# One VectorE instruction for the row maxima of both row halves, four of seven banks for VectorE, and new urgencies

**Profiler page.** One profiled execution on the slowest core, in us unless ns is written; L12 is line 12 of the kernel. 1 busy time (PEld: TensorE's weight loads), 2 busy tenths in 40 slices (PEclk: granted clock), 3 DMA queues, 4 the chain that ended last, 5 costly groups with the idle time before them and its releaser, 6 DMA issues. The chain is left out here.

```text
span 577.9 us, 15518 instructions; the slowest of 8 cores (571.5 to 577.9 us)
## 1 busy us (share of the span) xinstructions
PE 491.4 (85%) x5812; PEld 267.1 (46%) x5812; DVE 444.9 (77%) x1194; ACT 391.2 (68%) x688; POOL 184.2 (32%) x429
## 2 busy tenths in 40 slices
PE   1446888899999998999899989999999668998987
PEld 0233344353454444535345445444354444555887
DVE  6727898979987968997997898999974658973531
ACT  1221673678789687868788789777689535668873
POOL 0153331606344354443452363514227400020000
PEclk9856697999999999899999999999999986999998
DMA  7497503001340312220160052221000221100000
GB/s 174 122 217 196 139 3 89 2 2 38 103 102 2 99 44 54 86 70 1 38 188 17 3 139 56 78 58 39 2 3 1 82 61 45 28 3 3 1 6 5
DMA packets 33086, 34.68 MB, mean 60 GB/s; under 512 B 8125, under 2 KB 27366, under 8 KB 32598
## 3 DMA queue, kind: packets, MB, share of 16 engines
q1 hardware_dynamic: 33014, 33.71, 22.5%
HBM read 23.20 MB, written 10.29 MB: 58 GB/s over the span
## 5 line engine op out<-in xcount | busy, mean ns | idle before, releaser
L1367 DVE TENSOR_REDUCE top<-banks 128x1 f32<-128x512 f32 (+2 forms) x496 | 284.2, 627 | 23.2 <-PE banks L1342 15.7
L1454 ACT ACTIVATE probs<-banks 128x512 f32<-128x512 f32 (+4 forms) x403 | 249.9, 684 | 74.3 <-PE banks L1423 43.6
L1482 PE MATMUL bank_pv<-probs,values 128*18 128x256 f32 (+2 forms) x2304 | 148.8, 353 | 2.3 <-POOL probs L1461 1.9
L1461 POOL TENSOR_SCALAR_AFFINE_SELECT probs<-probs 128x512 f32<-128x512 f32 x96 | 60.8, 638 | 177.0 <-ACT probs L1454 176.8
L1335 PE MATMUL banks<-k_first,q_stack 56*128 56x512 f16 (+3 forms) x416 | 72.4, 367 | 12.2 <-DVE top L1367 6.8
L1423 PE MATMUL banks<-q_stack,k_first 58*128 58x256 f16 (+3 forms) x704 | 70.6, 277 | 11.7 <-DMA q_stack<-neg_top 5.0
L1482 PEld LDWEIGHTS bank_pv<-probs,values 128*18 128x18 f32 x2304 | 50.2, 97 | 48.2 <-issue 27.0
L1335 PEld LDWEIGHTS banks<-k_first,q_stack 56*128 56x128 f16 x416 | 19.6, 95 | 61.6 <-issue 24.9
L1423 PEld LDWEIGHTS banks<-q_stack,k_first 58*128 58x128 f16 x704 | 25.8, 95 | 47.1 <-ACT probs L1454 15.0
L1164 POOL TENSOR_TENSOR split_q<-work,split_q 128x256 f16<-128x256 f32 (+2 forms) x20 | 15.7, 784 | 68.3 <-ACT split_q L1127 68.2
L1342 PE MATMUL banks<-ident,mask_b 64*128 64x64 bf16 (+1 forms) x576 | 36.4, 204 | 0.0
(11 more groups left out here) (158 smaller groups left out, 694.8 us busy)
## 6 DMA issues: line engine op xcount, KB each, us to landing
we<-in_we SPq DMA_DIRECT2D x9, 512.0 KB, 3.6
q_scratch<-split_q SPq DMA_DIRECT2D x11, 256.0 KB, 2.7
q_stack<-q_scratch SPq DMA_DIRECT2D x12, 224.0 KB
k_scratch<-split_k SPq DMA_DIRECT2D x8, 256.0 KB, 2.8
w<-in_wd SPq DMA_DIRECT2D x8, 256.0 KB, 5.3
k_scratch<-split_k SPq DMA_DIRECT2D x16, 128.0 KB, 2.0
q_stack<-q_scratch SPq DMA_DIRECT2D x4, 448.0 KB
k_first<-k_scratch SPq DMA_DIRECT2D x6, 256.0 KB
```

The costliest lines, as they stand in the source:

```text
L1367: nc.vector.reduce_max(dst[:, half * HM + heads[0]:half * HM + heads[0] + len(heads), qt], bank_of("max", q, i)[:, 0:len(heads) * n].rearr ...
L1454: last = nc.scalar.activation(dst, src, ACT.Exp, scale=exp_scale)
L1461: nc.gpsimd.affine_select(out=tile, in_=tile, compare_op=ALU.is_ge, fill=0.0, base=0, pattern=[[0, G], [1, P]], channel_multiplier=-1).the ...
L1482: last = nc.tensor.matmul(bank_pv[r % len(bank_pv)][32 * g:32 * g + 2 * V_COLS, first + lo:first + hi], values[:, par, x, s // 2 * G + g, ...
```

**Old kernel.**

| | before |
|---|---|
| median of 3 runs (lowest to highest) | 580.39 us (578.93 to 617.37) |
| the profiled execution | 579.78 us |
| its span on the slowest core | 577.9 us |
| busy PE / DVE / ACT / POOL | 491.4 / 444.9 / 391.2 / 184.2 us |
| row maxima on DVE (L1367) | 496 instructions, 284.2 us |

**Computes.**

```python
rel = jnp.einsum('bhqd,ld->bhql', q + u[None, :, None, :], r)
scores = (scores + _rel_shift(rel, S, S)) * HEAD_DIM ** (-0.5)
scores = jnp.where(mask[None, None], NEG, scores)
p = jax.nn.softmax(scores, axis=-1)
ctx = jnp.einsum('bhqk,bhkd->bhqd', p, v).transpose(0, 2, 1, 3).reshape(B, S, D_MODEL)
```

**Patch.** The two halves of a `max` item become one item: one semaphore count after both banks are full, one `reduce_max` over both banks where they are neighbours, two where they aren't, and both banks come free together. The planner prefers neighbouring banks for `max` as it did for `score`. VectorE may hold four unread banks (three before). In the planner's costs, transfers and loads are counted somewhat differently, and `SOONER` has new numbers. The masked maxima of the last layer stay two instructions (with one count).

```diff
-            items += [(i, k0, n, half, list(range(m, m + per))) for m in range(0, HM, per) for half in range(HALVES)]
+            items += [(i, k0, n, list(range(m, m + per))) for m in range(0, HM, per)]
...
-MOST = {"act": 4, "dve": 3}
+MOST = {"act": 4, "dve": 4}
...
     def lag(self, other):
         if self.name[0] in TRANSFERS:
-            return 30 if other.name[0] in TRANSFERS and other.name[0] != "load" and self.name[0] != "shift" \
-                else LANDING.get(self.name[0], 1500)
+            in_turn = other.name[0] in TRANSFERS and (self.name[0], other.name[0]) not in (("store", "load"), ("shift", "shift"))
+            return 30 if in_turn else LANDING.get(self.name[0], 1500)
...
-        add("dve", ("max", q, i), 152 + 1.04 * columns * len(heads) + 170 * masked + 245 * merges, last and ("dve", last),
+        add("dve", ("max", q, i), 152 + HALVES * 1.04 * columns * len(heads) + 412 * masked + 245 * merges, last and ("dve", last),
...
-        if stage.name[0] == "score":
+        if stage.banks == HALVES:
             side = min(((b, b + 1) for b in range(BANKS - 1)), key=lambda pair: max(map(freed_at, pair)))
             if max(map(freed_at, side)) <= max([at, *map(freed_at, free)]) + APART:
                 return side
...
-            for half in range(HALVES):
-                mm[half].then_inc(dve_ready, 1)
+            mm.then_inc(dve_ready, 1)
...
         def dve_max(dve, q, i):
...
-                got, g = bank_of("max", q, i), half * HM + heads[0]
-                nc.vector.tensor_tensor_reduce(got[:, 0:n], got[:, 0:n], mask_own[:, slot_of(k), 0:n], 1.0, NEG, ALU.add,
-                                               ALU.max, dst[:, g, qt:qt + 1]).then_inc(dve_took, 1)
+                for half, got in enumerate(halves_of("max", q, i)):
+                    last = nc.vector.tensor_tensor_reduce(got[:, 0:n], got[:, 0:n], mask_own[:, slot_of(k), 0:n], 1.0,
+                                                          NEG, ALU.add, ALU.max,
+                                                          dst[:, half * HM + heads[0], qt:qt + 1])
+            elif high == low + 1:
+                last = nc.vector.reduce_max(of_heads(dst[:, :, qt], heads),
+                                            in_heads(banks[:, low:high + 1, :], heads, n), AX.X)
             else:
-                plain_max(q, i, dst)
+                for half, b in enumerate((low, high)):
+                    last = nc.vector.reduce_max(of_heads(dst[:, :, qt], heads)[:, half:half + 1],
+                                                in_heads(banks[:, b:b + 1, :], heads, n), AX.X)
+            last.then_inc(dve_took, 1)
...
-        def plain_max(q, i, dst):
-            qt, k0, n, half, heads = max_items(QUADS[q][0])[i]
-            nc.vector.reduce_max(dst[:, half * HM + heads[0]:half * HM + heads[0] + len(heads), qt],
-                                 bank_of("max", q, i)[:, 0:len(heads) * n].rearrange("p (g n) -> p g n", n=n), AX.X)\
-              .then_inc(dve_took, 1)
+        def of_heads(column, heads):
+
+            column = column.rearrange("p (h m) -> p h m", m=HM)
+            return column[:, :, heads[0]:heads[0] + len(heads)]
+
+        def in_heads(part, heads, n):
+
+            return part[:, :, 0:len(heads) * n].rearrange("p h (m n) -> p h m n", n=n)
```

More of the change, by code:

```diff
@@ L272 @@
 SLACK = {"pe": 300, "act": 200, "dve": 300, "pool": 300, "sp": 300}
[L276 to L280, removed]
[3 rows of a table removed]
[L284 to L287, removed]
+SOONER = {("act", "a"): 2230, ("act", "b2"): -5688, ("act", "copy"): -1686, ("act", "d"): -28866,
+          ("act", "exp"): -4786, ("act", "gates"): -9275, ("act", "gelu"): 6425, ("act", "high"): -4033,
+          ("act", "score"): -2400, ("act", "up"): -13956, ("dve", "a"): -992, ("dve", "choose"): 1486,
+          ("dve", "context"): 2552, ("dve", "d"): -1751, ("dve", "down"): 2053, ("dve", "input"): -3892,
+          ("dve", "logits"): 1729, ("dve", "low"): -1534, ("dve", "max"): -119, ("dve", "x"): -4638,
[3 rows of a table added]
+          ("pool", "d"): -3537, ("pool", "mask"): 1763, ("sp", "first"): 2153, ("sp", "late"): -11492,
+          ("sp", "load"): 2273, ("sp", "rot"): 22890, ("sp", "shift"): 12631, ("sp", "store"): 5572,
+          ("sp", "table"): 2577, ("sp", "wa"): -2143, ("sp", "wd"): -10389, ("sp", "we"): -3532}
 class Stage:
@@ L298, in readers @@
     def readers(self):
[L300 to L303, removed]
+        return [(self.bank, self.name)] if self.bank else []
     def lag(self, other):
         if self.name[0] in TRANSFERS:
-            return 30 if other.name[0] in TRANSFERS and other.name[0] != "load" and self.name[0] != "shift" \
-                else LANDING.get(self.name[0], 1500)
+            in_turn = other.name[0] in TRANSFERS and (self.name[0], other.name[0]) not in (("store", "load"), ("shift", "shift"))
+            return 30 if in_turn else LANDING.get(self.name[0], 1500)
         if self.engine == other.engine:
@@ L395, in ring_time @@
         keys = K_SLOTS * len(block_tiles(name[1])) * P if name[0] == "load" or name[2] == "k" else 0
-        return (slots + keys) * (1.42 if name[0] == "load" else 1.1) / (1 + (name[0] == "load" and in_haste(name[1])))
+        return (slots + keys) * (1.42 if name[0] == "load" else 1.1) \
+            * ((HH - HM if name[2] else HM) / HH if name[0] == "load" and in_haste(name[1]) else 1)
     return {"shift": 50, "we": 1500, "wd": 2500, "wa": 1000, "late": 4500, "rot": 1500}.get(name[0], 0)
@@ L461, in quad_stages @@
     items, n, a = max_items(k), n_tiles(k), proj_of(k)
-    for i, (qt, k0, columns, half, heads) in enumerate(items):
+    for i, (qt, k0, columns, heads) in enumerate(items):
         last = ("max", q, i - 1) if i else q and ("max", q - 1, len(max_items(QUADS[q - 1][0])) - 1)
[L464 to L468, removed]
+        diag = not is_own(k) and k0 + columns == (tiles_of(k)[qt] + 1) * P
+        add("pe", ("max", q, i), in_rows(len(heads) * columns) + 10 + diag * (10 + in_rows(P * len(heads))),
+            i == 0 and ("sp", load_of(k, s)), q == i == 0 and ("sp", ("table",)), last and ("pe", last),
+            bank="dve", shape="rows")
         masked, merges = is_own(k) and k0 == HALF * slot_of(k), two_chunks(k) and i == len(items) - 1
-        add("dve", ("max", q, i), 152 + 1.04 * columns * len(heads) + 170 * masked + 245 * merges, last and ("dve", last),
+        add("dve", ("max", q, i), 152 + HALVES * 1.04 * columns * len(heads) + 412 * masked + 245 * merges, last and ("dve", last),
             i == 0 and q >= 2 and ("dve", ("top", q - 2)))
@@ L661, in plan @@
                 stage.held = [*stage.held, holder[b]]
-                stages[stage.bank, stage.name].ns += TWO_PARTS * (stage.name[0] == "score" and half and b != stage.at[0] + 1)
-                holder[b] = fills[stage.bank][half - stage.banks if stage.name[0] == "max" else -1]
+                stages[stage.bank, stage.name].ns += TWO_PARTS * (half and b != stage.at[0] + 1)
+                holder[b] = fills[stage.bank][-1]
         if stage.data:
@@ L684 @@
     _bank = BANK_OF.get(_name)
-    if _name[0] == "max":
-        DVE_NO[_name], DVE_NO[(*_name[:2], _name[2] + 1)] = len(DVE_NO), len(DVE_NO) + 1
-    elif _bank == "dve":
+    if _bank == "dve":
         DVE_NO[_name] = len(DVE_NO)
@@ L906, in bank_of @@
         def bank_of(*use):
-            if use in BANKS_AT:
-                return banks[:, BANKS_AT[use][0], :]
-            return banks[:, BANKS_AT[(*use[:2], use[2] - 1)][1], :]
+            return banks[:, BANKS_AT[use][0], :]
         def halves_of(*use):
@@ L1312, in pe_max @@
             k, s = QUADS[q]
-            qt, k0, n, half, heads = max_items(k)[i]
-            par, outs = layer_of(k) % 2, [bank_of("max", q, i + half) for half in range(HALVES)]
+            qt, k0, n, heads = max_items(k)[i]
+            par, outs = layer_of(k) % 2, halves_of("max", q, i)
             if q == 0 and i == 0:
@@ L1326, in pe_max @@
             diag = not is_own(k) and k0 + n == (tiles_of(k)[qt] + 1) * P
-            mm = [None, None]
             for at, m in enumerate(heads):
@@ L1334, in pe_max @@
                         lo, hi, cols = key_runs(rows_, s, m, k0, n, par)[r]
-                        mm[half] = nc.tensor.matmul(outs[half][:, at * n + lo:at * n + hi], q_stack[rows_, q0:q0 + P],
-                                                    cols, start=at == r == 0,
-                                                    stop=at == len(heads) - 1 and r == runs - 1 and not diag)
+                        mm = nc.tensor.matmul(outs[half][:, at * n + lo:at * n + hi], q_stack[rows_, q0:q0 + P],
+                                              cols, start=at == r == 0,
+                                              stop=at == len(heads) - 1 and r == runs - 1 and not diag)
             for j in range(2 * diag):
@@ L1341, in pe_max @@
```

(22 more changed lines are left out.)

**Estimate beforehand.** The prediction took TensorE to bound the attention layers, with VectorE close behind. From 580.4 us it took off 6.5 us of TensorE's waits for maxima and about 0.5 more, giving 573.5 us, between 562 and 585 us.

**Outcome.** Change in run time: +2.6%.

The change made the kernel slower: 594.3 us (median of 4 runs, 593.4 to 597.0) against 579.7 us, a ratio of 1.026 with a 95% interval of 1.022 to 1.031. The predicted range ended at 585 us. Some executions of any of these kernels are slow ones by chance (one of the four of the kernel before took 617.4 us); the medians include them, the ratios leave them out.

The account below looks back on a forecast made before the run.

Parts of the forecast that it names:

- VectorE's saving: In the row maxima, a merged instruction saves about 80 ns per pair, 15 to 20 us of VectorE's work in all.
- What of it reaches the end: Most of VectorE's saving does not, TensorE being fuller; TensorE's waits for maxima, 6.5 us, mostly do, and about 0.5 more.
- The fourth bank as the remedy for TensorE's waits: A second pair fills while VectorE reads the first, removing most of TensorE's 6.5 us of waits for maxima.
- Coarser release: A pair's first bank comes free about 0.6 us later; ScalarE is left three banks when VectorE holds four.
- The new urgencies: Across the whole kernel, they reorder everything by a few microseconds either way.

**Why the prediction was wrong.**

The prediction was 573.5 us, in a range of 562 to 585 us, with 8% for slower by over 2%. It came out 594.3 us, 2.6% slower. The main cause is the release of the banks. Before, VectorE gave the first bank of a pair back as soon as its half was read; the change gives both back when both are read. With every engine's order held as it was before, pairs released together and still read by two instructions took 597.0 us against 580.4 us of the kernel before on the same chip. Neighbouring banks without that took 580.1 us, and waiting for both banks but returning them one by one took 580.0 us. So late return of the first bank, with the banks that are then picked, costs some 14 to 17 us by difference (the two were not measured apart), and TensorE's waits for a maximum rose from 13.4 to 28.4 us. In the kernel after, merging takes some 8 us off this and the new order adds some 5 us: its matmuls are busy 10.3 us longer, at a lower mean clock, and its idle time is 6.2 us shorter.

Point by point:

- **VectorE's saving: right.** About 80 ns per pair, 15 to 20 us in all, was forecast; its busy time fell from 444.9 to 427.4 us, 17.5 us. The saving per pair is nearer 62 ns, from start to start (1134 ns against two of 598 ns); the forecast took it from a run of four that holds the last one's tail.
- **What of it reaches the end: under-sized.** I let 6.5 us reach the end. Merging by itself was worth 8.9 us in the new order (603.2 to 594.3 us) and 7.6 us in the old one (597.0 to 589.4 us). In the old order TensorE's waits for maxima fell with it from 28.4 to 22.9 us, which fits that a pair's banks are held for less time.
- **The fourth bank as the remedy for TensorE's waits: wrong.** The waits for maxima between 60 and 520 us were to go from 6.5 us to near nothing and went to 14.4 us. I read those 6.5 us as the price of too few banks. They were what was left with early release: of the 552 fills with scores in the old plan of banks, 176 have a first half as the last maximum that they wait for, counted from the plan. The runs with four banks for VectorE don't speak for it either: with halves as before and urgencies (the planner's offsets) searched anew for each, three banks took 576.7 us and four 587.8 us. Each rests on one table of one search, so that 11 us is an indication and not a price.
- **Coarser release: seen, and mis-sized.** This is the step that failed. The prediction said that "the first bank of a pair comes free about 0.6 us later" and gave it no term in the sum. 0.6 us in each of 264 pairs is 158 us of later release; about one tenth of it on the path is what was measured. TensorE was 92 to 93% busy between 150 and 350 us, working through seven banks in a fixed order, and a late bank stops everything behind it: in one place laid side by side TensorE began the next scores 0.84 us after VectorE started reading before, and 1.28 us after it with pairs, 0.43 us of it idle.
- **The new urgencies: about right in size for this rule.** They were given a few microseconds either way. Merged pairs in the old order took 589.4 us and in the new order 594.3 us, 4.9 us more. The profiled executions show what kind of time it is: PE busy 490.5 and 500.8 us, idle 97.1 and 90.9 us. The new order idles less and runs more at the lower clock. The rows of the kernel after between 440 and 520 us show where some of it lies (PE, PEld, DVE, ACT, POOL busy, clock, DMA):

```profile
440.00:480.00 40.00, 29.40 (x281) 17.16 (x280) 16.79 (x71) 25.74 (x41) 18.00 (x43) 0.90 0.17 47
480.00:500.00 20.00, 14.63 (x130) 6.98 (x130) 15.87 (x53) 8.78 (x17) 0.88 (x2) 0.68 0.17 47
500.00:520.00 20.00, 16.14 (x246) 7.94 (x248) 17.38 (x42) 8.02 (x16) 0.00 (x0) 0.83 0.06 16
```

- In the kernel before, the same three stretches had a clock of 0.88, 0.82 and 1.00, and ScalarE was busy 13.6 us of the last 20 instead of 8.0 us. TensorE was busy 18.6 and 18.9 us of the last two stretches, and 14.6 and 16.1 us in the kernel after: there it has the gaps. The new urgencies in the old kernel took 594.2 us, but that is a table on a rule that it wasn't chosen for. Why this order meets more of the low clock than the other was not tested by itself, and it stays open; nor was the price of late release measured in the new order. Orders searched anew with three banks for VectorE show the same form of loss: with pairs 595.5 us against 576.7 us with halves, of which TensorE's idle time is 7.0 us and its longer busy time 11.4 us, at a mean clock of 0.916 for 0.939.

By terms: 579.2 us before, + 17.9 us for the joint hand-over (two instructions, old order), - 7.6 us for merging, + 4.9 us for the new order is 594.4 us; the kernel took 594.3 us. This sum closes by the way it is made, as each term is the step from one run to the next; it is a path, and no second proof. The medians come from different chips; by the ratios to the kernel before on the same chip, the steps are + 2.7%, - 1.0% and + 0.9%.

The Trainium skill, "Perfetto Trace Analysis", section "Optimizing Scalar/DVE Operations", has both sides of this trade: it says that grouping into larger operations can raise throughput if the engine is saturated, and "If Scalar/Vector aren't saturated, but are causing bubbles on other engines, breaking up instructions may allow work to be completed sooner." By that rule, with VectorE busy 77% of the span before, the trace agrees: halves read and released one by one took 580.1 us, merged pairs 589.4 us in the same order. The runs add a distinction: breaking up the instruction alone, with both banks still released together, made it 597.0 us. The long instruction itself was a gain of 6 to 10 us over two that are released together, and what had to stay broken up was the release.

**What to carry to other kernels.**

Before two small operations on a shared buffer become one, count how many of the next producers need only the first part: merging moves the release of every part to the end of the whole, and where the producer is over 90% busy and works in order, that can cost twice what the merged instruction saves (16 to 18 us against some 8 us here). A wait that is small in the profile (6.5 us) is small under the present granularity, and is no bound on what a coarser one costs. And when a change comes with a new schedule, hold the order fixed and change the mechanism alone: a schedule searched for one rule and run with another says little (the kernel before lost 15 us by the new one's schedule alone). The banks are a part of such a schedule too.

**What the runs showed of the hardware.**

The clock was a cost of its own that no count of instructions shows. Between pairs in the old order and the kernel after, TensorE's idle time fell by 6.2 us and its busy time rose by 10.3 us for the same 5812 matmuls, with the mean granted clock at 0.942 and 0.922; from 480 to 500 us of the kernel after, it was 0.68, so part of that stretch ran at 1.2 instead of 2.4 GHz. The busy time and clock of three pieces of it, and a part of TensorE's timeline:

```profile
486.00:489.00 3.00, 2.97 (x12) 1.52 (x11) 2.84 (x11) 1.55 (x4) 0.00 (x0) 0.50 0.00 0
489.00:492.00 3.00, 1.53 (x14) 0.47 (x14) 2.92 (x11) 0.29 (x2) 0.00 (x0) 0.95 0.20 44
492.00:495.00 3.00, 2.20 (x20) 0.78 (x20) 2.97 (x11) 1.92 (x3) 0.00 (x0) 0.62 0.46 121
...
491.48 0.38 PE L1326 MATMUL banks<-k_first,q_stack 56*128 56x512 f16 x2
492.80 0.59 PE L1380 MATMUL banks<-shift_ident,top 128*4 128x128 f32 x2 [0.95 <-DVE top L1347]
493.32 0.60 PE L1326 MATMUL banks<-k_first,q_stack 56*128 56x512 f16 x2
```

TensorE was busy 2.97 of 3 us at a clock of 0.50, then the clock rose to 0.95 while TensorE was busy only 1.53 of 3 us, and then it fell to 0.62: it rose behind the full piece and fell behind the thin one. A fill of L1326 of the same shape takes 0.38 us ahead of the gap of 0.95 us and 0.60 us behind it; the gap stands at the place where the clock fell, and need not be all that made it fall. The Trainium skill, "TensorE: Matmul & The Clock Gate", section "What's actually happening", says that the gate follows how busy the engine has been recently; by that rule, the trace agrees.

VectorE's instruction over two banks costs no more than its columns: 1218 ns for 1024 columns against 679 ns for 512 is 1.05 ns a column, the same as within one bank (134 ns for 128 columns), so crossing into the neighbouring bank costs nothing that these rows show.
